# A cross-attention stage over eight batches: its loop over pairs of batches written out

## The edit

`batches` no longer opens a loop of the program on each engine. It is an ordinary loop of the host language over batches 0 to 6, so each engine's instructions for seven batches stand one behind the other, and each wait has a constant. What was told apart by the type of `b` is told apart by its value: only batch 6 leaves out the loads two batches ahead; the waits for the setup, which before stood in batches with constant `b`, stand in batch 0 alone.

```diff
-        def batches(eng, one):
+        def batches(one):
 
-            with eng.Fori(0, BATCH // 2 - 1) as pair:
-                one(2 * pair, 0)
-                one(2 * pair + 1, 1)
-            one(BATCH - 2, 0)
+            for b in range(BATCH - 1):
+                one(b, b % 2)
...
-                    last = isinstance(b, int)
+                    last = b == BATCH - 2
...
-                batches(sp, steady)
+                batches(steady)
...
-                        if isinstance(b, int):
+                        if b == 0:
                             pe.wait_ge(queries_loaded.sem, queries_loaded.at(0, 3))
...
-                        if isinstance(b, int):
+                        if b == 0:
                             pe.wait_ge(v_setup.sem, v_setup.at(0, 3))
                             pe.wait_ge(ones_set.sem, ones_set.at(0, 3))
```

More of the change, by code:

```diff
@@ L537, in _ @@
                 make_keys(0)
-                batches(g, steady)
+                batches(steady)
                 divide(BATCH - 1)
@@ L649, in _ @@
                 trial(0)
-                batches(a, steady)
+                batches(steady)
                 for j in range(len(KEYS)):
@@ L816, in _ @@
                 trial(0, 0, None)
-                batches(pe, steady)
+                batches(steady)
                 scores(BATCH - 1, 0)
@@ L959, in _ @@
                 trial(0, None)
-                batches(v, steady)
+                batches(steady)
                 turn_sums(BATCH - 1)
```

## The program it belongs to

```python
x = x + _L0_xattn_ref(_layernorm(x), ctx_2048, _lenS2, ...)   # the stage of the change
x = x + _L0_attn_ref(...)      # causal self attention, gated
x = x + _L0_ffn_ref(...)       # top-2 of 8 experts
x = x + _L1_xattn_ref(...)     # grouped cross attention over the same context
x = x + _L1_attn_ref(...)
x = x + _L1_ffn_ref(...)

# _L0_xattn_ref
q = rms_norm(x @ w_q.T + b_q, g_q).reshape(b, -1, HEADS, HEAD_DIM)
k = rms_norm(ctx_txt @ w_k.T + b_k, g_k).reshape(b, -1, HEADS, HEAD_DIM)
v = (ctx_txt @ w_v.T + b_v).reshape(b, -1, HEADS, HEAD_DIM)
k_img = rms_norm(ctx_img @ w_k_img.T + b_k_img, g_k_img).reshape(...)
v_img = (ctx_img @ w_v_img.T + b_v_img).reshape(...)
img_x = attention(q, k_img, v_img)
txt_x = attention(q, k, v, kv_mask)
out = (txt_x + img_x).reshape(b, -1, DIM)
return out @ w_o.T + b_o
```

## The kernel as it stood

| what | before |
|---|---|
| median of 3 runs | 1970.34 us |
| the profiled execution's own time | 1970.93 us |
| its span in the profile | 1969.2 us |
| TensorE matmul busy | 1690.6 us, 86% |
| VectorE busy | 1275.6 us, 65% |
| ScalarE busy | 906.6 us, 46% |
| GpSimd busy | 565.5 us, 29% |
| mean granted TensorE clock | 0.943 |
| first and last scores of the changed stage (L778) | 75.1 and 579.0 us |

### One profiled run, no edit

How to read it: one execution, slowest core, us unless ns; L and a number is a source line. 1 busy time by engine, 2 the same in 40 slices (tenths; PEclk the granted TensorE clock), 3 DMA queues, 4 the chain that set the end, 5 groups by cost and what they waited for, 6 DMA issues and landing times. The chain is left out here.

```text
span 1969.2 us, 37427 instructions
## 1 busy us (share of the span) xinstructions
PE 1690.6 (86%) x13588; PEld 1109.0 (56%) x13588; DVE 1275.6 (65%) x2465; ACT 906.6 (46%) x1509; POOL 565.5 (29%) x564
## 2 busy tenths in 40 slices
PE   5789788788966887678999999999999999997566
PEld 2455455555543566333765748476674848566444
DVE  6575376357525775458777686877768687765674
ACT  6356545645633442235436363644636364462223
POOL 5133033213303333007043151604215160420110
PEclk9999899999977998888999999999999999999678
DMA  3765584387454002143112021211212120110100
GB/s 125 188 159 141 115 206 127 95 191 169 107 132 144 10 9 110 58 144 99 46 55 70 31 70 45 90 45 55 69 33 70 43 90 35 55 35 25 52 16 25
DMA packets 100888, 166.44 MB, mean 85 GB/s; under 512 B 16521, under 2 KB 91175, under 8 KB 100010
## 3 DMA queue, kind: packets, MB, share of 16 engines
q1 hardware_dynamic: 67402, 112.07, 17.3%
q10 hardware_dynamic: 33376, 52.79, 12.1%
HBM read 137.07 MB, written 27.77 MB: 84 GB/s over the span
## 5 line engine op out<-in xcount | busy, mean ns | idle before, releaser
L1856 DVE TENSOR_TENSOR gqa_work<-gqa_big_ps,gqa_work 128x512 f32<-128x512 f32 x208 | 140.8, 690 | 121.1 <-PE gqa_big_ps L1648 103.9
L1668 PEld LDWEIGHTS gqa_pv_ps<-gqa_v,gqa_work 128*128 128x128 f32 x1664 | 199.7, 191 | 7.4 <-ACT gqa_work L1511 3.3
L1547 PE MATMUL gqa_big_ps<-gqa_weights_ctxT,gated_weights_wqk 128*128 128x416 f32 (+1 forms) x524 | 199.9, 522 | 4.5 <-DVE gqa_by_sin L1804 4.5
L1668 PE MATMUL gqa_pv_ps<-gqa_v,gqa_work 128*128 128x129 f32 x1664 | 202.2, 275 | 0.0
L1648 PE MATMUL gqa_big_ps<-gqa_q,gqa_k 128*128 128x256 f32 x832 | 198.0, 381 | 1.2 <-DVE gqa_peaks L1832 1.2
L1511 ACT ACTIVATE gqa_work<-gqa_work 128x1024 f32<-128x1024 f32 x104 | 109.9, 1057 | 174.0 <-DVE gqa_work L1856 174.0
L1606 PE MATMUL gqa_pv_ps<-gated_weights_wv,gqa_weights_ctxT 128*128 128x512 f32 x384 | 186.5, 609 | 3.0 <-ACT gqa_v L1442 3.0
L1804 DVE SCALAR_TENSOR_TENSOR gqa_by_sin<-gqa_big_ps,gqa_norm_w,gqa_sin 64x416 f32<-64x416 f32 (+1 forms) x260 | 169.1, 650 | 6.2 <-POOL gqa_k L1340 0.2
L1340 POOL TENSOR_TENSOR gqa_k<-gqa_k,gqa_by_sin 128x416 f32<-128x416 f32 (+1 forms) x128 | 127.2, 994 | 152.6 <-DVE gqa_by_sin L1804 149.8
L1648 PEld LDWEIGHTS gqa_big_ps<-gqa_q,gqa_k 128*128 128x128 f32 x832 | 151.9, 190 | 31.2 <-issue 11.5
L1832 DVE TENSOR_REDUCE gqa_peaks<-gqa_big_ps 128x1 f32<-128x416 f32 (+1 forms) x256 | 133.7, 583 | 41.9 <-PE gqa_big_ps L1628 41.9
(11 more groups left out here) (439 smaller groups left out, 3199.5 us busy)
## 6 DMA issues: line engine op xcount, KB each, us to landing
cross_k_stack<-cross_k_spread ACTq DMA_DIRECT2D x32, 672.0 KB, 13.4
gqa_work<-gqa_rstd_rows SPq DMA_DIRECT2D x24, 832.0 KB, 4.9
cross_k_stack<-cross_k_spread ACTq DMA_DIRECT2D x32, 528.8 KB, 9.6
gqa_weights_ctxT<-in_ctxT SPq DMA_DIRECT2D x7, 1601.0 KB, 6.5
cross_k_spread<-cross_k_parts SPq DMA_DIRECT2D x24, 448.0 KB, 6.3
cross_k_spread<-cross_k_parts SPq DMA_DIRECT2D x24, 352.5 KB, 2.9
gqa_pos<-in_pos SPq DMA_DIRECT2D x10, 800.5 KB, 4.2
gqa_work<-gqa_rstd_rows SPq DMA_DIRECT2D x8, 834.0 KB, 4.2
```

What stands on the lines that cost most here:

```text
L1547: mm = pe.matmul(big_ps[:, u % 3, 0:hi - lo], wk[:, m, g * D:(g + 1) * D], ctxT[:, m, lo:hi], start=(m == 0), stop=(m == CH - 1))
L1668: mm = pe.matmul(pv_ps[:, i // 3, i % 3 * 129:i % 3 * 129 + 129], prob[0:n, j % SLOTS, i, :], v_sb[0:n, PLACE[j], i // 2, :], start=(j == ...
L1856: v.tensor_tensor(prob[0:n, j % SLOTS, 4 * half:4 * half + 4, :].rearrange("p i k -> p (i k)"), big_ps[0:n, 2 * (j % 2) + half, :], peak_r ...
```

## Measured

Run time stayed within half a per cent, down by 0.33%.

The kernel after the change takes 1964.81 us (median of 20 runs, 1956.68 to 1971.53) against 1970.53 us before (20 runs): ratio 0.9967, 95% interval 0.9953 to 0.998. That is 5.7 us faster, where 20.8 us were forecast; 1964.81 us lies outside the stated range. The profiled execution took 1967.80 us, its span is 1966.1 us, 3.1 us under that of before, and the instructions fell from 37427 to 36405.

What follows compares the result with a forecast made beforehand. TensorE was taken to set the pace, with nothing beside the two ways back on the path. Removing them gave 1970.3 - 20.8 = 1949.5 us, predicted as 1950 us with a range of 1940 to 1964 us.

Steps and rivals of the forecast that it cites:

- TensorE sets the pace, and waits computed from a register cost nothing: In the changed stage TensorE is busiest, 57 to 60 us a batch; looped batch 64.44 us against straight 64.38 us.
- The two stops at the loop's head go, with what the clock loses behind them: At the loop's head, TensorE's idle 8.80 and 8.15 us before the first scores vanish, with clocks of 0.93 and 0.95.
- Each of these two batches falls to the straight batch's 64.38 us, and the others stay: Batches behind the ways back fall from 75.67 and 73.91 us to 64.38 us, saving 11.29 + 9.53 = 20.8 us.
- Code that is never repeated has to be brought in all the time: Possible give-back in the six unrolled batches: two code stops each during stacked-key loads, 6 x 7.0 = 42 us, ending at 1992 us.
- Batch 6, straight already and without a stop, speaks for the others: The batch behind the loop, 64.38 us without a stop, was evidence against two code stops in each unrolled batch.
- the first batch, left alone as it had no way back before it: The first batch, 68.28 us, was expected to stay unchanged.
- One or two stops at most: Across the unrolled batches, at most one or two code stops like the 3.51 us one behind the loop, within the range.
- The clock was counted with the stops removed, not with those brought in: In the two batches behind ways back, the 20.8 us saving included the lowered clock's 1.4 to 2.8 us more busy time.

## Afterwards

### Why the prediction was wrong: the straight line gives most of it back, in waits for its own code and in the clock

The main cause, outright. Taking the loop off TensorE removed two stops at its head, 8.80 and 8.15 us, and brought four shorter ones, 0.6 to 2.7 us, into the midst of other steps, beside the one that the first step had before as well (2.21 us then, 1.50 us now). A step is the walk over one batch. At these points TensorE waits for the next 16 KB piece of its own instructions, which comes in through DMA engines that the stacked keys and the context keep full at the start of each step: each stop ends 1.4 to 1.7 us behind the landing of such a piece. Behind three of the five (1.50, 2.70 and 0.60 us) the clock also fell to half for some microseconds; behind those of 1.79 and 1.17 us it did not. With the transfer of the stacked keys nearly left out, the same unrolling is worth 14.6 us (1947.8 us looped, 1933.3 us straight, medians); with it in place it is worth 5.7 us (1970.5 to 1964.8 us). The forecast was 20.8 us.

Point by point:

- *TensorE sets the pace, and waits computed from a register cost nothing.* Held. With TensorE alone looped and all others straight the kernel took 1966.4 us (ratio 0.9994, 0.9975 to 1.0012), the time of before; with TensorE alone straight it took 1960.2 us (ratio 0.9952, 0.9936 to 0.9968). The steps without a stop take 64.1 to 65.7 us in the kernel with TensorE alone looped, 63.98 to 64.44 us in that of before.
- *The two stops at the loop's head go, with what the clock loses behind them.* Held: the 75.67 and 73.91 us steps are gone. What the stops consist of was not known then. With the key transfers nearly gone each is 3.6 us, so about 5 us of each was code behind keys.
- *Each of these two batches falls to the straight batch's 64.38 us, and the others stay.* This is the step that failed. The two came to 70.80 and 67.43 us, 6.4 and 3.1 us too much; the three batches that had taken 64 us inside the loop rose by 1.9, 3.7 and 2.1 us, and the first by 0.7 us. The sum over seven was to fall by 20.8 us and fell by 3.0 us in the two profiled executions.
- *Code that is never repeated has to be brought in all the time.* So it has, but a loop of this length does not spare it: over the five steps from the second on, TensorE's code came in 38 pieces before the change and in 33 after it. What the change moved is where the ends of the pieces fall.
- *Batch 6, straight already and without a stop, speaks for the others.* It was the wrong witness, as it is the one batch of the seven that loads no context ahead. In the changed kernel the second and the seventh step meet an end of a piece at nearly the same place, 236 and 229 matmuls into the step (the latter counted on from the other stops in pieces of 126.6). The second stopped for 1.79 us there and the seventh did not. With the context load moved some 12 us later the second step lost its stop too and took 64.38 us. The difference could be seen before the change, in what the engines moved: 131 GB/s in batch 6 against 157 GB/s in the equally long second batch. And the first batch, left alone as it had no way back before it, had a stop of 2.21 us in its midst, which spoke for more of them.
- *One or two stops at most.* There were five within the seven steps, 7.8 us in all (1.50, 1.79, 2.70, 1.17, 0.60), four of them new. In a straight line the ends of the pieces shift from batch to batch (837 matmuls are 6.6 pieces of 126.6), while in the loop they stand at the same place in every pass, and the second batch of the pair had no such stop in any of its three passes. That its ends lay where a late piece does no harm is likely; no run moved them by themselves. Nor does every end in the full stretch stop the engine: by the same count the fourth step has one some 207 matmuls in, and it cost about 0.1 us.
- *The clock was counted with the stops removed, not with those brought in.* TensorE's busy time over the seven steps was to fall by 4.2 us and rose by 7.3 us, from 405.84 to 413.18. Those 11.5 us are the larger part of the 17.8 us that are missing in the profiled executions; the rest is idle time.

Not all is code. Of the 11.5 us of busy time, 4.8 us lie in two steps where the clock fell behind something else. The step from 280.60 to 348.67 us has no stop on "issue" and still took 68.07 us at a clock of 0.95: its clock fell at 341 us, behind a wait of 0.79 us for ScalarE's copy of the values, while ScalarE was held 3.96 us at the issue of key transfers. In the next one the clock fell at 395 us, 40 us behind its code stop, in the same way: a wait of 0.75 us for the copy, with ScalarE held for 3.80 us. With the key transfers nearly out these two steps took 63.66 and 64.33 us. That the transfers cause this as well is likely and not shown by itself, nor that the straight line has any part in it. The two profiled executions differ by 3.1 us and the medians by 5.7 us; the spread of single runs is about 15 us, and where the other 2.6 us lie isn't settled. Leaving out the keys also shortens the end of the stage, equally in both kernels as far as is known; that is why they are compared with each other and not with before.

Two pages of the Trainium skill bear on this. "Runtime: NRT & Kernel Launch", section on instruction fetch mechanics, says that instructions are brought in by an engine's own DMA queue in blocks of 16 KiB or 256 instructions, the next one while the current one runs, that crossing a block's end is mostly hidden, and that a taken branch out of the present blocks waits for a fetch. The traces agree on the block (16.4 KB a packet; 126.6 matmul records, each with its weight load, to a piece) and on the branch, 3.6 us of idle time with the DMA engines nearly idle. That a block's end is hidden did not hold at six ends here, which cost 0.6 to 2.7 us, all of them where the DMA engines were full. By its advice to unroll, the change should have gained; it did, by 0.3%. "DMA: Bandwidth & Descriptors", section on queues, rings and completion order, says that each DMA engine takes turns between the queues it has work for. By that one would expect a piece of code to pass a long transfer soon. No run here shows how the turns were shared; that the wait hangs on the transfers is shown by the run in which the stops went with the keys.

### What to carry to other kernels

Unrolling takes away the way back, and it moves the ends of the 16 KB pieces of code to another place in every step. A long loop body needs its code brought in as well. So ask where in the step the transfers are dense and where the ends will fall in them. A batch that is already straight is a fair witness only if it runs beside the same transfers as the others. Count what a stop costs with the clock behind it: here the step with a stop of 2.7 us took 6.4 us more than a step without one, while a stop of 1.8 us left the clock alone and cost 1.9 us.

### What the runs showed of the hardware that I had not expected

- A stop of TensorE for code can be told from other "issue" time by counting, as the distances between the six were multiples of 126.5 to 126.7 matmul records, and by the q8 packet that lands 1.4 to 1.7 us before its end.
- A way back of TensorE costs 3.6 us of idle time with the DMA engines nearly idle and 8.2 to 8.9 us behind the key transfers; its step, at a clock of 0.95, is 5 us longer than the others even in the first case.
- It was the key transfers on q10 that held up the code for so long, at some 200 GB/s and a DMA share above 1. The context load of 1.6 MB, alone at the start of the step, stopped nothing; beside the keys it took part in three of the five stops, as these went or shrank to 0.42 us when it was moved.
- The stop at the same place of the same code had a very different price in clock: in the fifth step the one of 1.17 us left the clock at 1.00, and with the other engines looped, where it was 2.07 us, some 11 us at 0.50 followed.
